# Transposes for no result around quad 3's products, and layer 2's wait moved to the products that read m = 2 and 3

### What does this kernel compute?

```python
e = jnp.stack([tbl_0[ids[:, 0]], ..., tbl_39[ids[:, 39]]], axis=1)
z = jnp.einsum('bke,kef,bkf->bk', e[:, I], W, e[:, J])     # 780 pairs
h = jnp.concatenate([z, dense_ctx], axis=1)                # 796
h = jnp.maximum(h @ W_top1 + b_top1, 0.0)                  # 512
h = jnp.maximum(h @ W_top2 + b_top2, 0.0)                  # 256
y = h @ W_top3                                             # 1
```

### What was edited?

Two calls of a new `keep_warm` stand around multiply(3): 8 transposes of a 128 x 128 f32 identity into a free bank ahead of it, as soon as `s_prod` is 4 (quad 1 done), and 5 behind it, as soon as `s_prod` is 6 (quad 2 done). Nobody reads what they write: the banks are `half_banks(3, 0)`, which multiply(3) writes afresh, and `half_banks(2, 2)`, which multiply(4) writes afresh. For group 0's layer 2 the wait on `s_first_relu` goes from k = 0 to the k whose h1 is made by such a relu, k = 2 and 3, each with the count at which its own relu is done. `FIRST_RELUS` is the order in which they are made, m = 3 and then m = 2.

```diff
+WARM_AHEAD, WARM_BEHIND = (3, 8), (3, 5)
...
+FIRST_RELUS = sorted((m for m in range(N_M1) if early_tiles(0, m) > 0), key=lambda m: quad_of(("layer1", 0, m, early_tiles(0, m))))
...
                     if k == 0:
                         pe.wait_ge(s_drained, use("layer2", g, m))
-                        if g == 0:
-                            pe.wait_ge(s_first_relu, sum(t > 0 for t in EARLY_TILES[g]))
+                    if g == 0 and early_tiles(g, k) > 0:
+                        pe.wait_ge(s_first_relu, FIRST_RELUS.index(k) + 1)
                     mm = layer2(shared_ps[:], m, k)
...
+            def keep_warm(n, count, bank):
+
+                pe.wait_ge(s_prod, n)
+                for _ in range(count):
+                    pe.transpose(u_ps[:, bank, 0:P], eye[:], eye[:])
+
             for step in BEFORE:
                 side(step)
             multiply(0)
             for step in SIDE[0]:
                 side(step)
             for n in range(1, ALL_QUADS, 2):
+                if n == WARM_AHEAD[0]:
+                    keep_warm(2 * n - 2, WARM_AHEAD[1], half_banks(n, 0))
                 multiply(n)
+                if n == WARM_BEHIND[0]:
+                    keep_warm(2 * n, WARM_BEHIND[1], half_banks(n - 1, 2))
```

### Where does the old version spend its time?

The page is one execution under the profiler, slowest core; times in us unless marked ns, Lnnn a source line. Parts: engine busy times, 40 slices in busy tenths (PEclk is TensorE's granted clock), DMA queues, the critical chain, the costliest instruction groups (busy, mean ns, idle before and its releaser), DMA issues. The chain is left out here.

```text
span 637.6 us, 13758 instructions
## 1 busy us (share of the span) xinstructions
PE 611.8 (96%) x6028; PEld 169.7 (27%) x6028; DVE 542.8 (85%) x518; ACT 195.5 (31%) x160; POOL 437.7 (69%) x455
## 2 busy tenths in 40 slices
PE   9979999999999999999999999998999999999998
PEld 5322222222222222222322222222222222222222
DVE  7989999988888988899988997788988888788761
ACT  5462886600005500555515510026200000100003
POOL 6787777777777777777777777777777777771000
PEclk9989999999999999999999999999999999999999
DMA  6422610120000121011210001111100100010000
GB/s 210 150 74 60 220 48 14 47 80 14 14 16 13 15 47 16 13 15 46 58 37 14 15 14 16 15 14 31 30 14 15 16 14 14 15 31 21 2 2 0
DMA packets 20124, 23.97 MB, mean 38 GB/s; under 512 B 8392, under 2 KB 16280, under 8 KB 19808
## 3 DMA queue, kind: packets, MB, share of 16 engines
q0 software_dynamic: 14336, 7.37, 7.8%
q1 hardware_dynamic: 5568, 15.45, 6.9%
q10 hardware_dynamic: 160, 0.28, 0.1%
HBM read 21.96 MB, written 1.11 MB: 36 GB/s over the span
## 5 line engine op out<-in xcount | busy, mean ns | idle before, releaser
L883 DVE TENSOR_TENSOR prod<-u_ps,e_t 128x1024 f32<-128x1024 f32 x400 | 470.5, 1218 | 74.1 <-PE u_ps L1032 46.6
L653 POOL DMA_INDIRECT rows<-tables,ids_sb x448 | 436.9, 975 | 138.0 <-issue 136.0
L1032 PE MATMUL u_ps<-e_t,w_sb 32*128 32x512 f32 x1440 | 205.5, 640 | 14.9 <-DVE prod L883 14.2
L1044 PE MATMUL z_ps<-prod,ones 128*32 128x512 f32 x1600 | 193.0, 598 | 0.0
L1032 PEld LDWEIGHTS u_ps<-e_t,w_sb 32*128 32x128 f32 x1440 | 56.8, 183 | 151.0 <-DVE prod L883 123.4
L934 PE MATMUL shared_ps<-z_t,w_sb 128*32 128x512 f32 x728 | 87.4, 598 | 0.0
L740 ACT ACTIVATE far<-idh,row_no 125x2048 f16<-125x2048 f16 (+1 forms) x37 | 71.5, 1933 | 22.9 <-PE shared_ps L968 21.3
L1044 PEld LDWEIGHTS z_ps<-prod,ones 128*32 128x32 f32 x1600 | 41.5, 109 | 137.2 <-DVE prod L883 72.4
L968 PE MATMUL shared_ps<-onehot,tab 125*32 125x512 bf16 x1074 | 69.4, 387 | 1.4 <-ACT e_t L675 1.4
L743 ACT ACTIVATE onehot<-far 125x2048 bf16<-125x2048 f16 (+1 forms) x37 | 68.1, 1842 | 1.2
L709 ACT COPY z_t<-z_ps 128x512 f32<-128x512 f32 x28 | 16.4, 586 | 161.1 <-PE z_ps L1044 161.1
(11 more groups left out here) (56 smaller groups left out, 104.3 us busy)
## 6 DMA issues: line engine op xcount, KB each, us to landing
rows<-tables,ids_sb POOLq DMA_INDIRECT x448, 2.4
idh<-ids_half SPq DMA_DIRECT2D x10, 512.0 KB, 4.0
w_sb<-w SPq DMA_DIRECT2D x1, 1536.0 KB
w_sb<-w_int SPq DMA_DIRECT2D x1, 1152.0 KB
z_rest<-z_t SPq DMA_DIRECT2D x4, 256.0 KB
z_t<-z_rest SPq DMA_DIRECT2D x16, 64.0 KB
w_sb<-w_int SPq DMA_DIRECT2D x1, 896.0 KB
w_sb<-hot_tables SPq DMA_DIRECT2D x1, 640.0 KB, 6.9
```

The costliest lines, as they stand in the source:

```text
L653: pool.indirect_dma_start(out=rows[:, slot, t, :], out_offset=None, in_=tables, in_offset=bass.IndirectOffsetOnAxis(ap=ids_sb[:, at:at + 1 ...
L883: dve.tensor_tensor(prod[:, n % PROD_SLOTS, 2 * half:2 * half + 2, :], u_ps[:, bank:bank + 2, :], e_i, ALU.mult).then_inc(s_prod, 1)
L1032: mm = pe.matmul(u_ps[:, half_banks(n, r), :], w_sb[E * r:E * r + E, q * P:(q + 1) * P], e_t[E * r:E * r + E, e_slot(g, QUADS[q][0]), :], ...
L1044: mm = pe.matmul(z_ps[E * unit:E * unit + E, :], ones[:, E - FPC - FPC * pos:2 * E - FPC - FPC * pos], prod[:, n % PROD_SLOTS, unit, :], s ...
```

### What were the times without the change?

| what | us |
|---|---|
| median of 3 runs | 637.96 |
| lowest, highest of them | 637.31, 641.62 |
| the profiled execution | 639.38 |
| its span, first to last instruction | 637.6 |
| TensorE busy | 611.8 |
| VectorE busy | 542.8 |
| GpSimd busy | 437.7 |
| ScalarE busy | 195.5 |

### What was expected?

The prediction took TensorE, busy 96% of the span, to bound the kernel, with holes where VectorE is late. Fills 0 and layer 2's 0.75 took the profiled 639.38 to 638.6, and the median 637.96 to 637.2 us; range 635.7 to 639.0.

### Did it help?

New time over old: 0.9968, so close to no change.

The changed kernel takes 637.39 us (median of 22 runs, 636.79 to 638.72), the kernel before 639.41 (22 runs, 637.31 to 641.62). The ratio is 0.9968, 95% interval 0.9960 to 0.9976: 2.0 us, 0.3%, faster, and within 1%. The median of three runs on which the prediction stood, 637.96, was a low draw; no clock is on record for those three, so why is not shown. The profiled execution of the changed kernel took 637.83, its span 635.8.

What follows compares the result with a forecast made beforehand.

Steps and rivals of the forecast that it cites:

- What bounds, and the direct cost of the fills: TensorE bounds, busy 96%; transposes around quad 3's products fit in waits of 1.91 and 1.59 us, costing nothing, up to 0.1.
- The clock falls as before and the fills give nothing: Around quad 3 and the hot step, TensorE's clock still drops despite the transposes: gain 0, bounds -0.1 to 1.5 us.
- the nearest row: Kernel start: twelve transposes from 4.89 to 7.71, yet hot products still came 0.42 apart; taken as evidence that fills give nothing.
- the two single gaps: TensorE idle 1.3 and 1.5 us at 250 and 441 with clock kept at 1.00; evidence for a held clock.
- The size of a held clock: Hot step 1.48 instead of 2.75 and quad 4's products 1.14 instead of 1.39: some 1.5 us; rival's chance 0.32.
- Layer 2's 0.75: Behind quad 75, layer 2's first product starts 0.15 after VectorE's add, at 250.58 instead of 251.33: 0.75 us gained.
- That 0.75 passes the 26th chunk: At the tightest gathered rows, a lead up to 1.6 us passes, so layer 2's 0.75 reaches the end.
- the cap: 26th chunk's rows land at 537.9; 1.15 plus 0.44 to spare, so any lead beyond 1.6 us is lost there.
- the chunk already binds: Rival: unprofiled runs are already 1.42 us ahead of the gathers, leaving 0.2 of any lead: 637.8 us, chance 0.13.
- GpSimd gathers at its own pace: GpSimd idles 0.3 us of issue before each gather, never for a slot; an earlier TensorE doesn't make rows land earlier.
- The forecast of 637.2: Whole kernel: 0 from the fills and 0.75 from layer 2, stepped from the median 637.96 us; chance 0.46.

Runs made afterwards that it cites:

- the fills only: Kernel before plus both keep_warm calls (eight transposes ahead, five behind), layer 2's wait as before: 637.38 us against 639.79, ratio 0.9964.
- five behind, layer 2: Changed kernel without the eight transposes ahead; five behind quad 3's products and layer 2's moved wait stay: 637.08 us against 639.53 for the kernel before, ratio 0.9962.
- layer 2 only: Changed kernel without both keep_warm calls, so only layer 2's wait is moved: 638.86 us against 639.79 for the kernel before, ratio 0.9987.

### Why the prediction held its range, and which step failed

*What bounds, and the direct cost of the fills:* right. TensorE is busy 96%, and the transposes hide in the waits; eight take 1.09 and five 0.76, so 0.11 each (0.33 for three), the cheaper end, so even 0.88 and 0.84 us of idle time are left.

*"The clock falls as before and the fills give nothing":* wrong, and it was the main term. In the 22 runs of the changed kernel the clock never fell; in 75 of 81 of the kernel before it did. The step that failed is the choice of the nearest row: the start of one execution was read as a property of transposes, while the start of another, above, has the clock up after them. The better rows were the two single gaps in the earlier trace rows, which the prediction named and set aside. The Trainium skill's sentence on transposes (TensorE: Matmul & The Clock Gate, Part 4: PE-mode transpose) was quoted for the same conclusion; the measurement decides against it here: with five transposes as the only fill and the old wait the clock held in 6 of 6 runs, without them in 6 of 81.

*The size of a held clock:* 1.5 at its place, measured 1.53. In runs it is 2.2 at least: the kernel before takes a median of 637.26 in its 6 runs without a fall, 639.43 in the 29 at 0.997, and 639.72 in all 75 with a fall. Some 0.4 of that comes behind the place; VectorE's two builds of one-hot rows at 50 us take 1.41 with the fills only, 1.58 before (see GpSimd's pace, below). In 46 of the 75 runs the clock is 0.995 or lower, so it was down for longer than in the earlier trace rows, or more than once; no profile of the kernel before shows such a run.

*Layer 2's 0.75:* right at its place (0.88) and, alone, in time (0.9, with an interval that ends at nothing). *That 0.75 passes the 26th chunk:* alone the median says so, but in that profile VectorE waits 1.16 for the rows and turns them only 0.62 earlier than in the earlier trace rows; behind a lead that the clock gives it doesn't pass, and the moved wait adds nothing to the fills. So the mechanism of the cap was right, and its rival "the chunk already binds" fits the runs without a fall: the 6 of the kernel before take 637.26, no more than the changed kernel. The cap's size varies by 2.4 us, which the prediction took as fixed: the chunk's last gather is issued at 533.63 (five behind, layer 2), 534.80 (changed), 535.49 (before) and 536.03 (layer 2 only).

*"GpSimd gathers at its own pace":* wrong. It never waits for TensorE, but its gathers and VectorE's one-hot builds take longer where they meet. In the profile before, 69 of the 448 gathers overlap such a build (L824), and 47 of these take more than 0.99 us, up to 1.37; of the 379 others 5 do. The build can be the slower one too: six of the seven builds that start 0.47 to 0.57 behind a gather's start take 0.89 to 0.99, where most take 0.71 to 0.76. Timeline before, at one build, and after, at the same build:

```profile
209.33 1.22 POOL L653 DMA_INDIRECT rows<-tables,ids_sb  x1 [0.30 <-issue]
209.71 0.71 DVE L824 TENSOR_SCALAR onehot<-idh,row_no 125x2048 bf16<-125x2048 f16 x1
```

```profile
207.95 0.94 POOL L657 DMA_INDIRECT rows<-tables,ids_sb  x1 [0.30 <-issue]
208.46 0.95 DVE L828 TENSOR_SCALAR onehot<-idh,row_no 125x2048 bf16<-125x2048 f16 x1
209.20 1.02 POOL L657 DMA_INDIRECT rows<-tables,ids_sb  x1 [0.30 <-issue]
```

So an earlier VectorE meets the gathers at other moments, and both paces change. With the next such build (219.79, 0.97 and not 0.74) VectorE's lead over the kernel before falls between 205 and 221 us from 1.26 to 0.71, which is why quad 75's products are only 0.72 earlier; GpSimd's gathers there are shorter for it. That the meeting is the cause is read from these overlaps and not shown by a run, as none moves a build alone.

*The forecast of 637.2* lies beside 637.39 by luck: 0.75 from a median that was 1.45 too low, where 2.0 were gained.

### What carries over to other kernels?

A hole of an engine costs more than its length when the clock falls behind it; look at the granted clock behind each pair of holes close together, and try the later one first, which mattered more here. Before adding up two gains, ask what paces itself, here gathers that never wait for TensorE: a lead is worth only what the tightest of their deadlines lets through, and the control for it is to move that deadline. What paces itself need not be independent: check whether its steps stretch where another engine's overlap them. A behaviour of the chip that shows in one execution is one draw; the granted clock of every run tells how often it falls, and only a profile where, and at what cost.

### What did the runs show of the hardware, unexpectedly?

- Transposes with no use of their result keep TensorE's granted clock at 1.00: five of them, 0.76 us of work in a hole of 1.6, do so in 6 of 6 runs with nothing else changed, in 5 of 6 with layer 2's wait moved and in 4 of 10 with no transposes at the start; two in 1 of 10. They take 0.11 us each at 2.4 GHz; the earlier trace rows give 0.213 at 1.2 GHz.
- The same code at the start has the clock up at about 8 us in two of twelve profiles, and at 14.4 in that of the kernel before. The view by stretches prints 1.00 for both; only the pace of the products shows it.
- GpSimd's 448 gathers, with no wait for TensorE between them, end up to 2.4 us apart from one profile to another (the last is issued at 573.57 with five behind and layer 2, at 576.01 with layer 2 only). In the profile before, 47 of the 52 gathers above 0.99 us overlap a one-hot build on VectorE.
